# Next band's x units in pairs, a longer x ring, and the position bias at the head of the setup

## Chip, cores and metric

One Trainium2 chip, all 8 cores, each with one half of one image. The time is device microseconds of the slowest core; the cores exchange nothing.

## What is computed

A transformer-like block on x (4, 96, 256, 256), in float32 with an 8-bit part at the end:

```
x = x + Wp( conv5x5_depthwise(V) + window_attention(QK, V) )   with V, QK = 1x1 convolutions of layer_norm(x)
t = tokens(x);  x = t + W2( relu( W1( layer_norm(t) ) ) )      products rounded to fp8 (5 exponent, 2 mantissa bits)
```

The windows are 8 x 8 pixels, shifted by 4; there are three heads of 32. To the scores a bias is added that a small network makes from relative positions: relu(rel @ Wm1 + bm1) @ Wm2 + bm2 (225 different positions, 256 hidden, 3 heads), and at the image's edge a mask.

## The kernel before

A core has 128 rows, cut into four bands of 32. A band has 16 attention steps (UN = 16), each over 8 windows. Before a band can start, its normalised x must be in `win` and its V in `v_own`. This comes in **x units** of four tiles of 128 pixels: 22 a band, 27 for the last one, called the wrap band. A unit passes: load by SP into the ring `xin` (L314); statistics on DVE (`measure`, L780 to L789); one over the deviation on POOL (`rstd`, L968); normalise into the ring `xn` (DVE L795, in the setup also ACT L655); turn on PE (`turn`, L373); copy into `win` on ACT (`store_x`, through L633); value matmuls on PE (`values`, L381, sixteen a unit); copy into `v_own` on ACT (`store_values`, through L633, which is the line of the `copy` helper for all of them).

**Setup.** The first band's 22 units go alone. DVE normalises two tiles of each and ACT the other two. `xin` has 4 slots, `xn` 3. From the fifth unit on, SP issues with each x load two weight loads and two pieces of the convolution matrices (L330, L333, L334; 16 pairs of pieces). The position bias is spread over this stage: `positions` (L403) first; `near(i)` (L410, L411) behind the values of units 0 to 7; ACT's copy of the result at unit 11; `bias` (L419, sixteen matmuls with the 0/1 matrix `pick_s`) at unit 12; on DVE `constants` (L830) behind unit 15, which waits for all weight loads and the bias and makes the table.

**Between bands.** When all values are stored (s_ve) and all outputs of the band have landed (s_st, L283), SP and ACT each issue half of the border copies (`copy_borders`, L280 to L293, 28 DMAs each, 40 for the wrap band), which overwrite `area`. PE makes the first q and k (L446, L448) and the convolution: `from_own` (L480) four groups of channels ahead, then `from_halo` (L490) group by group, each waiting for its border copies; DVE copies the groups (L874). Then all engines meet, SP clears the semaphores, and the steps begin. The first two bands are one hardware loop with a jump at its end; the other two are written out.

**Steps.** Step n does attention n; the projection, sum and feed-forward of earlier steps run two to six steps behind (chunks c0 to c4, `chunks`, L202), so a band has 22 steps. Beside that, step n takes x unit n of the next band: statistics at step n, normalise (DVE alone) at n+1, turn and values at n+2, store of the values at n+3. The steps therefore go on to units + 3: 25 steps, 30 ahead of the wrap band, 22 in the last band. The order within a step is written out by hand on every engine. On PE: scores, q and k, attention with the first feed-forward product (L546, L554), turn of h (L561), **turn of the unit** (bank 6), projection (L578), va (L588), **values of the unit** (bank 5), second product F2 (L604), turn of the sum (L613), turn of the probabilities (L623). On ACT: probabilities, zt, **store of the values**, q, k, three y16 copies, ht, **copy into win**, exp, va, o16. On DVE: scores and row maximum (L903, L910), **statistics** of a chunk and the unit in one `measure`, attention scaled (L930, L932), residual sum (L938), **normalise** (L795), relu (L953), o16's bias (L957). On POOL: subtraction (L1000), `rstd` (L968), convolution added (L1007), normalise of the chunk (L1011, L1017), cast to fp8 (L1023), output sum (L1026). On SP: x load for unit n+2 (L350), the residual load (L358), the store (L361).

## Time and profile before

| | us |
|---|---|
| median of 3 runs | 976.98 (975.14 to 981.26) |
| profiled execution | 976.47 |
| span of its slowest core, core 4 | 974.6 |
| spans of the eight cores | 965.6 to 974.6 |
| PE, DVE, ACT, POOL busy | 822.2, 691.4, 595.9, 577.6 |

The span runs from the first to the last instruction of a core. Busy times are sums over the span, and matmuls overlap, so a busy PE is not a PE at its peak. "L12" is line 12 of the kernel. In the rows a tile's ring number is left out, so `area` and `kept` stand for all the tiles cut from them: `kept<-in_xr` is an x load, `area<-kept,meanvar,small` the normalise, `area<-v_own` a border copy.

### The profile page before, as it was taken

Reading aid. Unit: us, or ns where it says so; the run is one execution under the profiler, and the core shown is the slowest. Engines: PE = TensorE matmul, PEld = TensorE weight load, DVE = VectorE, ACT = ScalarE, POOL = GpSimd, SP = SyncE. Lnnn points to the kernel's source line nnn. Section 1 sums busy time; section 2 is a strip of 40 time slices with the busy share of each in tenths; the row PEclk is TensorE's granted clock in tenths of the full one; section 3 lists DMA queues with packets and bytes.
Section 4 is the critical chain, followed back from the end, with each engine's and each line's share of the span. In section 5 each row is a group of like instructions: output and inputs, shape, how many; then the busy total and the mean of one; then the engine's idle time right before and its main releaser. Section 6 shows DMA issues by size and latency. Waiting matters only on the chain. (4 is left out here: it accounts for less than half of the span.)

```text
span 974.6 us, 34800 instructions; the slowest of 8 cores (965.6 to 974.6 us)
## 1 busy us (share of the span) xinstructions
PE 822.2 (84%) x13965; PEld 636.6 (65%) x13965; DVE 691.4 (71%) x2417; ACT 595.9 (61%) x1220; POOL 577.6 (59%) x517
## 2 busy tenths in 40 slices
PE   5998889999876888999876988999877787799984
PEld 4777666777655766677655866777555674677762
DVE  4471578999881468999982578999976034478886
ACT  3461368898651177989762177988763004679974
POOL 3230156888880047888882047888884001579997
PEclk9999989999877989999979989999976797879996
DMA  6865311121215421112123311112212530001111
GB/s 182 243 194 107 76 37 49 52 75 59 67 58 95 68 73 51 51 51 76 50 74 96 91 54 51 51 51 75 65 61 66 99 77 17 26 25 52 51 51 50
DMA packets 49317, 70.64 MB, mean 72 GB/s; under 512 B 7360, under 2 KB 46984, under 8 KB 49152
## 3 DMA queue, kind: packets, MB, share of 16 engines
q1 hardware_dynamic: 43681, 61.26, 22.8%
q10 hardware_dynamic: 5472, 7.11, 3.2%
q8 instruction: 114, 1.87, 0.8%
q14 instruction: 50, 0.41, 0.1%
HBM read 41.55 MB, written 12.58 MB: 56 GB/s over the span
## 5 line engine op out<-in xcount | busy, mean ns | idle before, releaser
L633 ACT ACTIVATE kept<-ps 64x256 f32<-64x256 f32 (+3 forms) x384 | 187.9, 489 | 198.1 <-issue 117.8
L633 ACT ACTIVATE area<-ps 128x384 f32<-128x384 f32 (+4 forms) x449 | 221.1, 552 | 119.9 <-PE ps L623 51.1
L968 POOL TENSOR_TENSOR small<-small,power 128x4 f32<-128x4 f32 (+3 forms) x109 | 143.6, 1318 | 80.7 <-DVE small L789 77.9
L1000 POOL TENSOR_TENSOR area<-area 128x768 f32<-128x768 f32 x64 | 94.1, 1470 | 87.3 <-DVE area L910 86.9
L795 DVE TENSOR_SCALAR area<-kept,meanvar,small 128x96 f32<-128x96 f32 x315 | 139.4, 496 | 0.3 <-issue 0.3
L874 DVE COPY v_own<-ps 128x476 f32<-128x476 f32 (+2 forms) x58 | 37.9, 656 | 134.7 <-PE ps L490 132.0
L381 PE MATMUL ps<-wv_s,win 97*64 97x96 f32 x1428 | 95.6, 285 | 33.3 <-ACT win L633 29.4
L381 PEld LDWEIGHTS ps<-wv_s,win 97*64 97x64 f32 x1428 | 77.8, 161 | 53.3 <-issue 33.7
L1023 POOL CAST area<-area 128x1536 fp8e5<-128x1536 f16 x64 | 96.7, 1511 | 25.9 <-DVE area L953 25.8
L953 DVE TENSOR_SCALAR area<-area,cols 128x512 f16<-128x512 f16 x192 | 109.9, 625 | 0.3 <-ACT area L633 0.2
L903 DVE TENSOR_TENSOR area<-ps,table 128x384 f32<-128x384 f32 x144 | 66.0, 503 | 55.0 <-PE ps L458 52.6
L546 PEld LDWEIGHTS ps<-kept,area 128*64 128x64 f32 x1536 | 69.6, 145 | 43.4 <-issue 39.5
L546 PE MATMUL ps<-kept,area 128*64 128x66 f32 x1536 | 84.0, 238 | 10.4 <-ACT v_own L633 9.3
L991 POOL MEMSET area<- 1x512 f32 x4 | 2.1, 520 | 147.6 <-SPq L344 147.6
L780 DVE BATCH_NORM_STATS2 stats<-kept 128x6 f32<-128x96 f32 x357 | 65.2, 243 | 33.1 <-DMA kept<-in_xr 32.9
L446 PE MATMUL ps<-win,wqk_s 97*64 97x512 f32 x256 | 76.1, 670 | 10.8 <-issue 4.1
L1007 POOL TENSOR_TENSOR area<-area,v_own 128x384 f32<-128x384 f32 x64 | 77.7, 1214 | 6.1 <-DVE area L932 6.1
L490 PE MATMUL ps<-area,conv_halo 64*64 64x68 f32 (+1 forms) x1536 | 61.8, 233 | 18.2 <-DMA area<-v_own 18.1
L373 PE MATMUL ps<-ident_s,area 128*96 128x128 f32 x357 | 68.4, 323 | 10.2 <-ACT area L655 5.4
L554 PE MATMUL ps<-area,w_s 96*128 96x512 f16 x192 | 76.3, 428 | 0.4 <-DVE area L903 0.4
L633 ACT ACTIVATE v_own<-ps 128x384 f32<-128x384 f32 (+3 forms) x120 | 55.6, 498 | 27.0 <-PE ps L381 27.0
L490 PEld LDWEIGHTS ps<-area,conv_halo 64*64 64x64 f32 x1536 | 55.1, 139 | 22.5 <-DMA area<-v_own 19.6
(75 smaller groups left out, 1578.3 us busy)
## 6 DMA issues: line engine op xcount, KB each, us to landing
kept<-in_xr SPq DMA_DIRECT2D x93, 192.0 KB, 2.7
area<-in_xw SPq DMA_DIRECT2D x64, 192.0 KB, 2.6
out<-area SPq DMA_DIRECT2D x64, 192.0 KB, 1.9
conv_own<-in_own SPq DMA_DIRECT2D x16, 384.0 KB, 5.5
area<-v_own SPq DMA_DIRECT2D x40, 102.0 KB
area<-v_own ACTq DMA_DIRECT2D x40, 102.0 KB
conv_halo<-in_halo SPq DMA_DIRECT2D x16, 192.0 KB, 6.4
area<-v_own SPq DMA_DIRECT2D x60, 25.5 KB
```

The lines of the kernel that those rows point to most:

```text
L381: last = mm(ps[64 * h:64 * h + 64, bank, C * t:C * t + C], normal_x(u, wrap)[:, t, 64 * h:64 * h + 64], wv_s[:], start=True, stop=True)
L446: q = mm(ps[64 * i:64 * i + 64, first, :], wqk_s[:, 64 * i:64 * i + 64], x, start=True, stop=True)
L490: last = mm(out_of(g, k, w), conv_halo[64 * w:64 * w + 64, c0 + k, :], view(area, NB * (c0 + k), 64, (ROW, rows), (1, NB), at=64 * w), sta ...
L546: last = mm(o, pt_s[:, 2 * h + a, 64 * b:64 * b + 64], v_s[back % 2][:, 2 * a + b, :, VH * h:VH * h + VH], start=True, stop=True)
L554: mm(ps[:, bank, :], w1_s[:, 128 * h:128 * h + 128], ht[c3 % 2], start=True, stop=True).then_inc(s_f1, 1)
L633: return nc.scalar.activation(o, i, ACT.Copy, scale=scale)
L795: return v.tensor_scalar(xn[u % XN_RING][:, t, 0:c], xin[u % XIN_RING][:, t, 0:c], meanvar[:, u % 3, 4 + t, 0:1], small[:, u % 3, 2, 4 + t ...
L953: last = v.tensor_scalar(y[:, j, :], y[:, j, :], cols[:, 9 + j:10 + j], 0.0, ALU.add, ALU.max)
L968: gp.tensor_tensor(small[:, k, 2, lo:hi], small[:, k, 1, lo:hi], power[:, lo:hi], ALU.pow).then_inc(s_rl, 1)
L1000: gp.tensor_tensor(pp, pp, rowmax.unsqueeze(2).broadcast_to([128, 12, 64]), ALU.subtract).then_inc(s_sub, 1)
L1007: gp.tensor_tensor(o_s, o_s, conv_tile(back), ALU.add).then_inc(s_oa, 1)
L1023: gp.tensor_copy(z8[c3 % 2], y16[c3 % 2], saturate=False).then_inc(s_z8, 1)
```

## The change

Units 0 to 15 still go one a step. From the sixteenth (u = 16) on, two go in a step: `step_of`, `units_at`. The band's steps become 22, and 25 ahead of the wrap band. The second unit of a pair has its own columns in the statistics tiles (which grow from 8 to 12 columns) and its own PSUM banks: 3 for the turn, 4 for the values, beside 6 and 5. Of units from 16 on with four tiles, DVE normalises tiles 0 and 1 and ACT tiles 2 and 3, with a factor that DVE makes; ACT does its tiles behind va and ahead of o16. `xin` has 6 slots and `xn` 4. SP issues the residual load ahead of the x loads of a step, and an x load as soon as the unit six before it is normalised. PE waits, before group 3 of the convolution (bank 7), for the last o16 copy. In the setup the loads for the positions go ahead; a new `heads()` multiplies the hidden layer for all 225 positions at once, ACT copies it, eight small turns make what near(i) made, ACT copies that, and `bias()` follows the first unit's turn; the pick matrix is loaded behind x unit 1; `constants` comes behind unit 12.

```diff
@@ -35,14 +35,14 @@
 PAD = 32
-AREA = 9792
+AREA, KEPT = 9792, 5680
...
 CHUNK = 24
-XIN_RING, XN_RING, T_RING = 4, 3, 7
+XIN_RING, XN_RING, T_RING = 6, 4, 7
 LAG = 2
-BIAS_AT, PIECE = 12, 6
+CONSTANTS_AT, PIECE = 12, 6
@@ -108,7 +108,8 @@
         cut = cutter(area, AREA)
-        xn = [cut(4 * C).rearrange("p (t c) -> p t c", t=4) for _ in range(XN_RING)]
+        xn = [cut(4 * C).rearrange("p (t c) -> p t c", t=4) for _ in range(XN_RING - 1)]
+        xn.append(keep(4 * C).rearrange("p (t c) -> p t c", t=4))
@@ -232,11 +234,32 @@
-            return STEPS if nxt is None else max(STEPS, units_of(nxt) + 3)
-        def in_range(u, nxt):
-            return nxt is not None and 0 <= u < units_of(nxt)
+            return STEPS if nxt is None else max(STEPS, step_of(units_of(nxt) - 1)[0] + 4)
+        def step_of(u):
+            return (u, 0) if u < UN else (UN + (u - UN) // 2, (u - UN) % 2)
+        def units_at(n, nxt):
+            return [] if nxt is None else [u for u in range(units_of(nxt)) if step_of(u)[0] == n]
+        def columns(u):
+            n, second = step_of(u)
+            return n % 3, 8 if second else 4
+        def whole(u, wrap):
+            return unit_of(u, wrap)[2] == UNIT
+        def shared(u, wrap):
+            return u >= UN and whole(u, wrap)
+        def shared_until(u, wrap):
+            return sum(shared(k, wrap) for k in range(u + 1))
@@ -313,16 +336,19 @@
+            sp.dma_start(rel_s, rel).then_inc(s_positions, 16)
+            sp.dma_start(wm1_s, wm1).then_inc(s_positions, 16)
             load_x(0, 0, False)
-            for dst, src in [(rel_s, rel), (wm1_s, wm1), (wm2_s, wm2), (bm2_s, bm2), (ones_s, ones[:, 0:128])]:
+            for dst, src in [(wm2_s, wm2), (bm2_s, bm2), (ones_s, ones[:, 0:225])]:
...
             load_x(0, 1, False)
+            sp.dma_start(pick_s, pick).then_inc(s_pick, 16)
...
                 load_x(0, u, False)
-            loads = [(pick_s, pick), (masks_s, masks), (w1_f, w1), (w2_f, w2), (b2_f, b2), (cols[:, 3:6], b1),
+            loads = [(masks_s, masks), (w1_f, w1), (w2_f, w2), (b2_f, b2), (cols[:, 3:6], b1),
@@ -346,8 +372,6 @@
                 for n in range(last_step(nxt)):
-                    if n >= 2 and in_range(n + XIN_RING - 2, nxt):
-                        load_x(band + 1, n + XIN_RING - 2, True)
@@ -356,6 +380,13 @@
                         sp.dma_start(flat(t_ring[load % T_RING]), xw[band * UN + load]).then_inc(s_xres[load % 2], 16)
+                    if nxt is not None and n == 0:
+                        loaded = XIN_RING
+                    while nxt is not None and loaded < units_of(nxt) and step_of(loaded - XIN_RING)[0] + 1 <= n:
+                        if shared_until(loaded - XIN_RING, nxt):
+                            sp.wait_ge(s_xna, shared_until(loaded - XIN_RING, nxt))
+                        load_x(band + 1, loaded, True)
+                        loaded += 1
@@ -402,18 +433,27 @@
-            def near(i):
-                o = ps[0:120, 7, 3 * i:3 * i + 3]
+            def heads():
+                o = ps[0:HEADS, 7, 0:225]
+                mm(o, bm2_s, ones_s, start=True, stop=False)
...
                     pe.wait_ge(s_hid_e, k + 1)
-                    mm(o, hid[:, k, 15 * (7 - i):15 * (15 - i)], wm2_s[:, k, :], start=(k == 0), stop=False)
-                mm(o, ones_s[:, 0:120], bm2_s, start=False, stop=True).then_inc(s_near, 1)
+                    last = mm(o, wm2_s[:, k, :], hid[:, k, :], start=False, stop=(k == 1))
+                last.then_inc(s_heads, 1)
+            def near():
+                pe.wait_ge(s_heads_e, 1)
+                for i in range(WS):
+                    last = tp(ps[0:120, 2, HEADS * i:HEADS * i + HEADS], heads_s[:, 15 * (7 - i):15 * (15 - i)],
+                              ident_s[0:HEADS, 0:HEADS])
+                last.then_inc(s_near, 1)
...
                 pe.wait_ge(s_near_e, 1)
-                pe.wait_ge(s_weights, 16 * 11)
+                pe.wait_ge(s_pick, 16)
@@ -421,17 +461,16 @@
             positions()
+            heads()
             pe.wait_ge(s_ident, 16)
+            near()
             first_turn(0)
+            bias()
...
                 first_values(u - 2)
-                if u < 2 + WS:
-                    near(u - 2)
-                if u == BIAS_AT:
-                    bias()
@@ -459,6 +498,8 @@
+            pe.sem_inc(s_o16, UN)
@@ -473,6 +514,8 @@
                     c0, n = groups[g]
+                    if g == 3:
+                        pe.wait_ge(s_o16, UN)
@@ -561,12 +604,14 @@
                         reader[7] = s_ht, c2 + 1
-                    if in_range(n - 2, nxt):
-                        pe.wait_ge(s_xn, n - 1)
-                        free(6)
-                        turn(n - 2, 6, nxt)
-                        reader[6] = s_xh, n - 1
+                    for u, bank in zip(units_at(n - 2, nxt), (6, 3)):
+                        pe.wait_ge(s_xn, u + 1)
+                        if shared(u, nxt):
+                            pe.wait_ge(s_xna, shared_until(u, nxt))
+                        free(bank)
+                        turn(u, bank, nxt)
+                        reader[bank] = s_xh, u + 1
@@ -590,11 +635,11 @@
                         reader[va_bank(n + 1)] = s_vae, n + 2
-                    if in_range(n - 2, nxt):
-                        free(5)
-                        values(n - 2, 5, nxt)
-                        reader[5] = s_ve, n - 1
+                    for u, bank in zip(units_at(n - 2, nxt), (5, 4)):
+                        free(bank)
+                        values(u, bank, nxt)
+                        reader[bank] = s_ve, u + 1
@@ -679,6 +724,10 @@
                 nc.scalar.activation(hid[:, part, :], ps[:, 3 + part, 0:225], ACT.Relu).then_inc(s_hid_e, 1)
+            act.wait_ge(s_heads, 1)
+            copy(heads_s, ps[0:HEADS, 7, 0:225]).then_inc(s_heads_e, 1)
+            act.wait_ge(s_near, 1)
+            copy(near_s, ps[0:120, 2, 0:24]).then_inc(s_near_e, 1)
@@ -688,9 +737,6 @@
                     store_values(k - 3, (k - 3) % 3)
-                if k == BIAS_AT - 1:
-                    act.wait_ge(s_near, WS)
-                    copy(near_s, ps[0:120, 7, 0:24]).then_inc(s_near_e, 1)
@@ -755,6 +801,16 @@
                         last.then_inc(s_vae, 1)
+                    for u in units_at(n - 1, nxt):
+                        if shared(u, nxt):
+                            k, at = columns(u)
+                            act.wait_ge(s_nm, shared_until(u, nxt))
+                            act.wait_ge(s_back, u + 1 - XN_RING)
+                            for t in (2, 3):
+                                last = nc.scalar.activation(xn[u % XN_RING][:, t, :], xin[u % XIN_RING][:, t, :], ACT.Identity,
+                                                            bias=small[:, k, 0, at + t:at + t + 1],
+                                                            scale=small[:, k, 2, at + t:at + t + 1])
+                            last.then_inc(s_xna, 1)
@@ -859,7 +916,7 @@
                 unit(u)
-                if u == BIAS_AT + 3:
+                if u == CONSTANTS_AT:
@@ -914,11 +971,13 @@
                         sources.append((0, t_ring[c1 % T_RING], 4))
-                    if in_range(n, nxt):
-                        dve.wait_ge(s_xin[n % XIN_RING], 16 * (n // XIN_RING + 1))
-                        if n >= 3:
-                            dve.wait_ge(s_xn, n - 2)
-                        sources.append((4, xin[n % XIN_RING], unit_of(n, nxt)[2]))
+                    for u in units_at(n - 3, nxt):
+                        dve.wait_ge(s_xn, u + 1)
+                        if shared(u, nxt):
+                            dve.wait_ge(s_xna, shared_until(u, nxt))
+                    for u in units_at(n, nxt):
+                        dve.wait_ge(s_xin[u % XIN_RING], 16 * (u // XIN_RING + 1))
+                        sources.append((columns(u)[1], xin[u % XIN_RING], unit_of(u, nxt)[2]))
@@ -937,13 +996,16 @@
                                         t_ring[c0 % T_RING], ALU.add).then_inc(s_t, 1)
-                    if in_range(n - 1, nxt):
-                        u = n - 1
-                        dve.wait_ge(s_rl, measured(u, nxt))
+                    for u in units_at(n - 1, nxt):
+                        k, at = columns(u)
+                        dve.wait_ge(s_rl, measured(n - 1, nxt))
+                        if shared(u, nxt):
+                            v.scalar_tensor_tensor(small[:, k, 0, at:at + 4], meanvar[:, k, at:at + 4, 0], -1.0,
+                                                   small[:, k, 2, at:at + 4], ALU.mult, ALU.mult).then_inc(s_nm, 1)
...
                             dve.wait_ge(s_back, u + 1 - XN_RING)
-                        for t in range(unit_of(u, nxt)[2]):
-                            last = normalise(u, t)
+                        for t in range(2 if shared(u, nxt) else unit_of(u, nxt)[2]):
+                            last = normalise(u, t, C, (k, at))
@@ -999,9 +1061,10 @@
                                          ALU.subtract).then_inc(s_sub, 1)
-                    unit = unit_of(n, nxt)[2] if in_range(n, nxt) else 0
-                    if c1 is not None or unit:
-                        rstd(n % 3, 4 if c1 is None else 0, 4 + unit, measured(n, nxt))
+                    units = units_at(n, nxt)
+                    if c1 is not None or units:
+                        rstd(n % 3, 4 if c1 is None else 0, columns(units[-1])[1] + unit_of(units[-1], nxt)[2] if units else 4,
+                             measured(n, nxt))
```

## Rows read from the trace of the kernel before

**Rows 1.** Two stretches, setup and tail: length, busy (count) by engine, clock, DMA.
```profile
core 4: us, PE busy (x) PEld busy (x) DVE busy (x) ACT busy (x) POOL busy (x), PEclk, DMA share, GB/s
34.00:46.00 12.00, 11.47 (x78) 9.58 (x78) 5.48 (x38) 5.26 (x14) 3.19 (x4) 1.00 0.94 281
276.00:286.00 10.00, 8.74 (x70) 6.22 (x71) 7.22 (x26) 4.39 (x11) 9.11 (x9) 0.51 0.26 80
```
**Rows 2.** Groups by form, 0 to 78 us: count, busy us, mean ns, idle before.
```profile
L381 PE MATMUL ps<-wv_s,win 97*64 97x96 f32 x340 | 28.3, 334 | 0.5 <-ACT win L633 0.5
...
L373 PE MATMUL ps<-ident_s,area 128*96 128x128 f32 x85 | 21.3, 398 | 8.8 <-ACT area L655 5.4 <-ACT win L633 3.2
L655 ACT ACTIVATE area<-kept,small 128x96 f32<-128x96 f32 x42 | 17.2, 458 | 17.9 <-DVE small L802 16.1 <-DMA win<-in_ones 1.8
L780 DVE BATCH_NORM_STATS2 stats<-kept 128x6 f32<-128x96 f32 x85 | 15.8, 247 | 29.2 <-DMA kept<-in_xr 29.0 <-DVE table L856 0.2
...
L410 PE MATMUL ps<-area 128*120 128x3 f32 x32 | 7.7, 346 | 0.0
...
L411 PE MATMUL ps<-area 1*120 1x3 f32 x16 | 4.5, 347 | 0.0
...
L419 PE MATMUL ps<-area 120*64 120x24 f32 x32 | 3.2, 281 | 0.0
```
**Rows 3.** Timeline of the setup: start us, duration us, instruction, idle before.
```profile
5.02 1.86 PE L403 MATMUL ps<-area 3*128 3x225 f32 x4 [5.02 <-DMA area<-in_ones]
...
10.05 1.06 PE L373 MATMUL ps<-ident_s,area 128*96 128x128 f32 x4 [3.17 <-ACT area L655]
...
57.77 1.55 PE L381 MATMUL ps<-wv_s,win 97*64 97x96 f32 x16
```
**Rows 4.** DMA issues by line, whole span: count, KB each, median us to landing.
```profile
out<-area SPq DMA_DIRECT2D x64, 192.0 KB, 1.9
conv_own<-in_own SPq DMA_DIRECT2D x16, 384.0 KB, 5.5
...
conv_halo<-in_halo SPq DMA_DIRECT2D x16, 192.0 KB, 6.4
```
**Rows 5.** Timeline at the setup's end, border copies and first halo matmuls.
```profile
78.07 23.47 SPq L288 DMA_DIRECT2D area<-v_own  x28
...
87.04 1.05 PE L490 MATMUL ps<-area,conv_halo 64*64 64x68 f32 x28 [3.23 <-DMA area<-v_own]
```
**Rows 6.** Timeline between bands 0 and 1.
```profile
293.91 0.93 POOL L1026 TENSOR_TENSOR area<-area 128x384 f32<-128x384 f32 x1 [0.59 <-DVE area L957]
...
297.96 0.54 ACT L633 ACTIVATE v_own<-ps 128x384 f32<-128x384 f32 x1 [1.12 <-PE ps L381]
298.52 29.19 SPq L288 DMA_DIRECT2D area<-v_own  x28
301.85 28.02 ACTq L288 DMA_DIRECT2D area<-v_own  x28
312.32 1.05 PE L490 MATMUL ps<-area,conv_halo 64*64 64x68 f32 x28 [2.26 <-DMA area<-v_own]
```
**Rows 7.** Timeline of tail steps 18 to 21 of band 0.
```profile
276.88 1.66 POOL L968 TENSOR_TENSOR small<-small,power 128x8 f32<-128x8 f32 x1
...
290.68 0.59 ACT L633 ACTIVATE win<-ps 96x512 f32<-96x512 f32 x1
...
291.41 0.88 PE L381 MATMUL ps<-wv_s,win 97*64 97x96 f32 x16 [1.12 <-ACT win L633]
```
**Rows 8.** Timeline between bands 1 and 2.
```profile
518.21 0.93 POOL L1026 TENSOR_TENSOR area<-area 128x384 f32<-128x384 f32 x1 [0.59 <-DVE area L957]
...
522.82 23.34 SPq L288 DMA_DIRECT2D area<-v_own  x28
```
**Rows 9.** Timeline ahead of the wrap band.
```profile
736.43 0.36 DVE L957 TENSOR_TENSOR area<-area,b_s 128x384 f16<-128x384 f16 x1
...
757.30 38.45 SPq L288 DMA_DIRECT2D area<-v_own  x40
```

50 lines of the change are left out of this document (26 added, 24 removed).

## The prediction

> **What bounds the kernel now.** I read the page first: over the whole span no engine is full, so the shares say nothing by themselves, and I went by stages. The times of the first and last instruction of each stage (timeline) cut the span into a setup (0 to 78.1 us, when the first border copies leave, [rows 5]), four bands, and between two bands a seam: the next band's x units that are not yet through, then the border copies and the convolution. The table by stage shows what the setup and two tails look like [rows 1]; the groups by form give the setup's prices [rows 2]; the start of the setup stands in [rows 3]; the loads' sizes in [rows 4], the three seams and a tail step in [rows 6 to 9].
>
> In the setup PE is busy nearly all the time (11.47 of 12 us in a middle stretch) while the DMA engines are at 0.94 [rows 1]: two near-bounds at once. PE's matmuls there are at the lower level of its clock: sixteen value matmuls take 1.55 us [rows 3] where the same sixteen take 0.88 us in a late tail step [rows 7]. DVE sits 29.0 us waiting for x [rows 2]. Everything behind the setup waits for its last stored value, so its end moves the whole rest.
>
> In a seam the border copies need two things: all values stored (s_ve) and all outputs of the band landed (s_st), since they write over the area. In the seam of bands 0 and 1 the last output is added at 293.91 + 0.93 = 294.84, the last value is stored at 298.50, SP starts at 298.52 and ACT, which has the loop's jump in its way, at 301.85 [rows 6]. In the seam of bands 1 and 2 the sum is ready at 519.14 and the copies leave at 522.82 [rows 8]. In the wrap band's seam (27 units) the last o16 is at 736.43, and the copies leave only at 757.30: 20.9 us in which there is nothing but x units, one a step [rows 9].
>
> **The setup.** Removed from PE's stream: eight near(i), 16 matmuls and 8 bias matmuls, 7.7 + 4.5 = 12.2 us [rows 2], each between the values of one unit and the turn of the next. Moved whole: the 16 pick matmuls, 3.2 us [rows 2]. Added: heads(), three matmuls over 225 columns; two such take 1.86 us [rows 3], so 2.8 us; a copy of ACT of about 0.4 us; eight small turns, between 0.12 and 0.48 us each (L410's 16 matmuls with weights as wide take 7.7/16 = 0.48 [rows 2]; a turn is one pass, so between a quarter and all of it), I take 0.24, 1.9 us; a second copy, 0.2 us. All of it now stands before ACT's first normalise. The hidden layer is stored at about 7.3 us (5.02 + 1.86 and a Relu [rows 3]); heads ends near 9.7, the copy near 10.1, the turns near 12.1, the copy near 12.4, ACT's two tiles (2 x 0.458 us, overlapping [rows 2]) near 13.3. The first turn moves from 10.05 [rows 3] to 13.4: 3.4 us late, and nothing hides it. The turn is 1.1, bias() 3.2, the second turn 1.1: PE is at unit 2 near 18.7. The pick load (480 KB) goes ahead of the ones row and of x 2 to 5, 1.8 us at 281 GB/s [rows 1], but x 2 is not wanted before 18 us. From unit 2 on there are 19.25 full turns of 1.06 us and 21.25 full values of 1.55 us left at the lower clock [rows 3]: 53.3 us, then 0.6 us for the last store (0.54 [rows 6]). The end is 72.6 us instead of 78.1: 5.5 us won with PE at the lower clock throughout. The other end is DMA: each unit from the sixth on brings one x load (as large as an output, 192 KB) and 384 + 192 KB of convolution matrices [rows 4], 0.79 MB, 2.8 us at 281 GB/s; sixteen of them from 13.3 us end at 58.3 us, the last unit needs some 4 us more: 62 us, 16 us won. Before, PE came to the higher clock only for the last units. For a stream without small matmuls I take the middle, shaded to the slow end because the slowest of eight cores counts: an end at 69 us, **9 us won**; 5 and 16 stay as bounds. The longer ring costs nothing: the six loads are issued two units ahead of the matrices, which takes DVE's 29.0 us of waiting off. The constants (about 3.4 us on DVE) come three units earlier; DVE waits for PE anyway; the weights that they wait for are ten loads, issued with units 6 to 10.
>
> *A rule on the clock.* In the setup PE is busy 11.47 of 12 us [rows 1], and late in it, at 57.77 us, sixteen value matmuls still take the 1.55 us of the 1.2 GHz level [rows 3]. The Trainium skill, "TensorE: Matmul & The Clock Gate" (Part 1: The HAM clock gate), has it that "the default state is throttled, and activity releases the throttle". By this rule a denser stream would run at 2.4 GHz for most of the setup, which would end where the loads allow, at 62 us; by the row it ends at 72.6. The trace of before leans to the row.
>
> **The paired steps.** Units from the sixteenth on go two a step. Per step with a pair, from rows:
> - DVE: four more statistics (0.25 each [rows 2]), four aggregates, about 1.3 us, and two operations on four columns; the normalising stays at four tiles. POOL's rstd grows by four columns: eight take 1.66 us [rows 7], so at most 0.8 more, in proportion; POOL is nearly full in step 18 (9.11 of 10 us [rows 1]), and I count 0.5 us.
> - PE: one more turn (1.06) and one more set of values (1.55 at the lower clock, 0.88 at the higher [rows 3, 7]). The second turn lies beside ACT's copy of the first unit (0.59 [rows 7]).
> - ACT: one more copy into win (0.59 [rows 7]), one more into v_own (0.54 [rows 6]), four normalising tiles, 4 x 0.458 = 1.8 us [rows 2]. These stand before the o16 copy, but PE is then at two sets of values (2 x 0.88 at best) and F2, which covers most of them; where that cover is gone they cost up to 1.8.
>
> On the path (turn, copy, values, F2, o16, DVE's bias, next step) I count the second values and the second store: 0.88 + 0.54 = 1.4 us at the higher clock, 1.55 + 0.25 + 0.54 = 2.3 at the lower. Bounds: 0.9 (values alone) and 5.6 (1.06 + 0.59 + 1.55 + 0.54 + 1.8, all in series). The clock is mixed (0.51 between 276 and 286 us [rows 1]), so d = 1.8 us a paired step. Step 17 adds 0.5 only, and step 21 of a plain band loses turn, copy and values before the last F2: -1.4 us.
>
> *Plain seams.* The last store moves by 0.5 + 3 x 1.8 - 1.4 = 4.5 us later, while s_ve, now ready with step 21's first copies, drops out as the releaser. What is late next is the last output's landing: 1.9 us from issue [rows 4] and 0.5 us for the wait and the issue. Seam 1-2: 519.14 + 4.5 + 2.4 = 526.0 against 522.82: **3 us lost**. Seam 0-1: SP now takes its own loop jump (3.3 us, as ACT from 298.50 to 301.85 [rows 6]) behind its last store, start near 303; ACT began at 301.85 before, and its late start held the first halo back (312.32, 10.5 us behind ACT's start [rows 6], against 9.0 us in the setup's seam, 78.07 to 87.04 [rows 5]), which a common start gives back: **0**.
>
> *Wrap seam.* Steps 22 to 29 shrink to 22 to 24. Up to the last o16 it adds 0.5 + 4 x 1.8 = 7.7 us; behind it a pair (two turns 2.1, two values 3.1), a unit of one tile (about 2) and stores, some 6.5 us in place of 20.9. 20.9 - 6.5 - 7.7: **6.5 us won**.
>
> *The rest.* In steps 0 to 15 the same operations run. The band's first residual load goes behind six x loads instead of four, about 1 us, and is used two steps later. The new wait of PE on s_o16 at group 3 asks for a copy that ends before three groups of matmuls are over; behind it stand only the remaining groups. If it were late, DVE would wait for the groups. XN_RING 4 takes no wait away that the trace shows in a band.
>
> Sum: -9 + 0 + 3 - 6.5 = -12.5 us against the profiled execution's 976.5 us (0.05% under the median of 976.98, so no correction): **964 us**. About 1% either way (9.8 us) is what a measurement of this kernel can tell from no change.
>
> **Rivals.** With setup gain g, all seams give 10 d - 21.6 (three paired steps in each of two plain bands, four in the wrap band; fixed parts -5.5, -2.2 and -13.9), so the total is 10 d - 21.6 - g.
> A. PE comes to the higher clock early in the setup, and it ends where DMA allows, g = 16; d stays. -19.6 us: 957 us. For it: the eight groups of tiny matmuls that broke the stream are gone. Against it: the stretch from 34 to 46 us is dense, and PE is slow well behind it [rows 1, 3]. 0.2.
> B. The pairs give back what the steps save: d = 2.6 (lower clock in every paired step, part of ACT's tiles uncovered), g = 5. About -1 us: 976 us. Here the change does not shorten the tails at all, it makes steps fewer and longer. For it: clock 0.51 from 276 to 286 us [rows 1]; POOL and ACT have chains of their own. 0.17.
> C. Slower: in each paired step the second unit goes in series behind the first, on ACT, whose queue holds both copies, four tiles and then o16. It decides above d = 3.1 us; at d = 5.6 it gives +25: 1002 us. Against it: second units have their own banks (3 and 4), and PE's values cover ACT. 0.06.
> The forecast, 957 to 972 us, has 0.57. The range takes in A with d = 1.3 (-25 us, 952) and B: 953 to 978 us. Under 967 us: two thirds of the forecast and A, 0.58; within 1%: the rest of the forecast and nearly all of B, 0.35; slower 0.07.
>
> **What would show it.** The first turn near 13.4 us; the copies after the setup leaving near 69 us (A: 62; B: 73), with DVE's wait for x nearly gone; the spacing of the setup's turns 2.6 us, then under 2. Paired steps of the tail longer than before by about 1.8 us; in both plain seams the last output's landing, not a value, as what the copies wait for; in the wrap seam some 14 us less between the last o16 and the copies. Wrong would be: a setup end above 75 us, paired steps of over 8 us, or steady steps that change their length.

## The result, and the profile after

The changed kernel takes 963.96 us (median of 4 runs, 962.68 to 966.9), the kernel before 977.01 us beside it: a ratio of 0.9865, 95% interval 0.9824 to 0.9906. Timed again on another chip it was 959.98 us against 976.38, 0.9833 (0.9804 to 0.9861). So it is faster by 1.3 to 1.7%, and the forecast of 964 us is met. Its steps are not all met, and most of what follows is about that. The profiled execution took 962.68 us; the views below are of it, and of core 4 where rows of before are of core 4.

To compare stages core by core I took from each core's timeline the first border copy of each seam and the first row maximum of each band, and the mean of the eight differences, in us (the last two columns are what lies behind the wrap band's copies, and the mean span):

```
                 setup  copies,  band 0  copies,  band 1  copies,  wrap    last    mean
                        conv             conv             conv     band    part    span
before            79.9   35.6    183.4    40.5    184.2    35.3    199.0   211.7   969.6
after             77.1   35.6    184.6    35.7    183.6    37.4    187.7   212.8   954.5
after, 2nd chip   75.0   36.0    185.4    35.7    184.0    37.3    189.1   212.8   955.2
forecast, after   70.9   35.6    187.9    36.0    187.2   35.3    192.5
```

The last row applies the prediction's terms to the row of before. Such stages are given for the experiments too, but for e6, in whose profile the die of cores 0 to 3 ran at a lower clock. A mean scatters by about 1 us between profiles of the same code: five profiles (the change twice, e1, e2 and e11) share the change's setup and gave 77.1, 75.0, 75.4, 75.4 and 74.9, mean 75.6. The sum came out, but the setup gave 4.3 us in place of 9, seam 0-1 some 3 in place of 0, and the wrap band 10 to 11 in place of 6.5.

**The setup.** The table by stage of core 4 after the change; first column the stretch, then busy time and count by engine, clock, DMA share and GB/s:

```profile
core 4: us, PE busy (x) PEld busy (x) DVE busy (x) ACT busy (x) POOL busy (x), PEclk, DMA share, GB/s
0.00:12.00 12.00, 5.23 (x18) 2.46 (x18) 3.21 (x25) 2.54 (x5) 4.50 (x11) 1.00 0.53 130
12.00:24.00 12.00, 10.43 (x83) 8.35 (x83) 8.77 (x63) 6.14 (x15) 4.67 (x5) 1.00 0.78 210
24.00:36.00 12.00, 7.78 (x85) 5.82 (x84) 4.32 (x30) 7.79 (x21) 3.08 (x3) 0.77 0.67 171
36.00:48.00 12.00, 6.42 (x54) 4.87 (x56) 7.55 (x52) 5.30 (x12) 3.22 (x3) 0.52 0.97 267
48.00:60.00 12.00, 8.04 (x96) 6.06 (x92) 8.88 (x63) 8.62 (x22) 5.13 (x5) 0.86 1.02 314
60.00:78.00 18.00, 14.44 (x153) 11.05 (x152) 7.22 (x50) 11.28 (x26) 4.10 (x4) 0.72 0.34 112
```

PE was the full engine of [rows 1]; here it is busy 52.3 of the 78 us (the sum of the column), and from 36 to 60 us it is the DMA engines that are full. The timeline of PE, core 4 (start, duration, instruction, idle before and its releaser):

```profile
9.08 0.93 PE L449 MATMUL ps<-ident_s,area 3*120 3x3 f32 x8 [0.53 <-ACT area L678]
13.40 1.06 PE L404 MATMUL ps<-ident_s,area 128*96 128x128 f32 x4 [3.39 <-ACT area L700]
14.39 3.21 PE L459 MATMUL ps<-area 120*64 120x24 f32 x32
...
23.95 0.88 PE L412 MATMUL ps<-wv_s,win 97*64 97x96 f32 x16
...
33.20 1.55 PE L412 MATMUL ps<-wv_s,win 97*64 97x96 f32 x16
38.27 1.06 PE L404 MATMUL ps<-ident_s,area 128*96 128x128 f32 x4 [3.52 <-ACT win L678]
39.27 1.55 PE L412 MATMUL ps<-wv_s,win 97*64 97x96 f32 x16
...
54.41 0.88 PE L412 MATMUL ps<-wv_s,win 97*64 97x96 f32 x16
```

The first turn starts at 13.40 us, the time that was worked out, but for another reason. The eight small turns are over at 10.01 us (9.08 + 0.93), where 12.1 was forecast. What the first turn then waits for is ACT's normalise, and that waits for the ones row of `win`. The first line is of core 4 after the change, the second of core 4 in e4 below, which has no `heads()` and no small turns ahead of its first turn:

```profile
12.43 0.82 ACT L700 ACTIVATE area<-kept,small 128x96 f32<-128x96 f32 x2 [2.19 <-DMA win<-in_ones]
```

```profile
11.81 0.83 ACT L692 ACTIVATE area<-kept,small 128x96 f32<-128x96 f32 x2 [5.20 <-DMA win<-in_ones]
```

In the mean of the cores the first turn comes at 13.5 and 13.3 us in the change's two profiles, at 13.5 in e4 and 13.3 in e8, both without the new work at the head, and at 10.6 before. So the later start belongs to the order of the loads. The one load that is new ahead of the ones row is the pick matrix; no run moves it alone, so that it is the cause is argued.

PE reaches the 2.4 GHz level at 23.95 us (0.88 us for sixteen value matmuls), far earlier than before, but does not stay there: it is back at 1.55 us at 33.20, at 0.88 again from 54.41 to 62.92 and at 1.55 from 65.59 to 70.89. And it waits: 3.5 us ahead of the turn at 38.27 us. What it waits for stands in the waits of DVE, 0 to 78 us, and two of these in DVE's timeline:

```profile
DVE stats L836 <- DMA kept<-in_xr: 25.4, 14, 4.8
```

```profile
35.59 0.74 DVE L836 BATCH_NORM_STATS2 stats<-kept 128x6 f32<-128x96 f32 x4 [4.31 <-DMA kept<-in_xr]
41.43 0.74 DVE L836 BATCH_NORM_STATS2 stats<-kept 128x6 f32<-128x96 f32 x4 [4.08 <-DMA kept<-in_xr]
```

25.4 us in 14 waits for x, where it was 29.0 [rows 2]: not "nearly gone". The x load of each unit stands in SP's queue with 0.58 MB of convolution matrices, and the queue has holes of its own. SP's timeline, core 4, and the same core in 2 us stretches:

```profile
20.13 3.19 SPq L359 DMA_DIRECT2D conv_own<-in_own  x1
...
25.41 1.99 SPq L356 DMA_DIRECT2D wp_s<-in_wp  x1
27.44 3.27 SPq L359 DMA_DIRECT2D conv_own<-in_own  x1
...
31.28 0.37 SPq L337 DMA_DIRECT2D kept<-in_xr  x1
```

```profile
26.00:28.00 2.00, 1.66 (x23) 1.35 (x24) 1.29 (x10) 2.00 (x7) 0.84 (x1) 1.00 0.78 182
28.00:30.00 2.00, 0.88 (x10) 0.54 (x9) 0.47 (x3) 2.00 (x7) 0.18 (x1) 1.00 0.10 33
30.00:32.00 2.00, 1.87 (x20) 1.39 (x18) 1.25 (x10) 1.29 (x5) 0.88 (x1) 0.61 0.39 48
```

An issue takes 0.43 us as a rule. One here takes 3.2 us and two in a row take 2 and 3.3 us, and the DMA engines run nearly dry behind the two (share 0.10, then 0.39). From 16.6 to 47.5 us an x load took 7.7 us from issue to landing (median of eleven).

**Seam 0-1**, core 4: last sum, both queues' copies, first halo matmuls.

```profile
295.50 0.91 POOL L1089 TENSOR_TENSOR area<-area 128x384 f32<-128x384 f32 x1 [1.15 <-DVE area L1019]
300.53 12.20 SPq L311 DMA_DIRECT2D area<-v_own  x15
300.55 12.02 ACTq L311 DMA_DIRECT2D area<-v_own  x14
...
309.89 1.50 PE L533 MATMUL ps<-area,conv_halo 64*64 64x68 f32 x28 [4.16 <-DMA area<-v_own]
```

ACT no longer starts 3.3 us behind SP [rows 6] but with it, and the first halo matmul comes 9.4 us behind the common start, where it came 10.5 us behind ACT's and 13.8 behind SP's.

**Seam 1-2**, core 4:

```profile
514.78 0.95 ACT L678 ACTIVATE v_own<-ps 128x384 f32<-128x384 f32 x2
...
517.42 0.91 POOL L1089 TENSOR_TENSOR area<-area 128x384 f32<-128x384 f32 x1 [1.15 <-DVE area L1019]
...
520.40 10.35 SPq L311 DMA_DIRECT2D area<-v_own  x12
520.42 9.87 ACTq L311 DMA_DIRECT2D area<-v_own  x11
```

The last values are stored at 515.7 us; the copies leave 4.7 us later and 2.1 us behind the last sum. An output lands 1.9 us (median) behind its issue [rows 4], so they wait for the last output's landing, no longer for a value [rows 8].

**Wrap band**, core 4:

```profile
740.63 0.36 DVE L1019 TENSOR_TENSOR area<-area,b_s 128x384 f16<-128x384 f16 x1 [1.07 <-ACT area L678]
...
742.04 1.54 PE L412 MATMUL ps<-wv_s,win 97*64 97x96 f32 x32 [1.09 <-ACT win L678]
...
745.23 5.13 SPq L311 DMA_DIRECT2D area<-v_own  x6
```

4.6 us from the last o16 to the copies, where it was 20.9 [rows 9]; a pair's 32 value matmuls take 1.54 us here, the higher level.

The tail as a whole is best read from the o16 instructions (the bias addition of DVE, one for each step). In us, mean of the eight cores: from the o16 of step 16 to that of step 21, and from there to the copies.

```
                       band 0           band 1           wrap band
                       steps  to copies steps  to copies steps  to copies
before                 25.3   5.2       25.1   5.6       25.3   20.4
after                  27.2   4.1       27.0   3.5       29.2    4.7
after, 2nd chip        27.6   4.5       27.3   3.5       29.8    4.9
single units (below)   25.4   4.9       25.1   5.1       25.3   20.7
```

### The profile page after: what moved, and what is told of

It reads as the page before. It is cut to its first block and busy times, and to the rows that moved or that the text cites. A ratio compares the mean times of both kernels' runs of the same rounds, so it can differ in the third digit from the quotient of the medians.

```text
span 960.9 us, 34745 instructions; the slowest of 8 cores (945.6 to 960.9 us)
## 1 busy us (share of the span) xinstructions
PE 790.8 (82%) x13931; PEld 614.1 (64%) x13931; DVE 683.1 (71%) x2384; ACT 609.9 (63%) x1265; POOL 571.1 (59%) x506
## 5 line engine op out<-in xcount | busy, mean ns | idle before, releaser
L1030 POOL TENSOR_TENSOR small<-small,power 128x4 f32<-128x4 f32 (+4 forms) x98 | 136.6, 1394 | 75.7 <-DVE small L845 73.5
L1015 DVE TENSOR_SCALAR area<-area,cols 128x512 f16<-128x512 f16 x192 | 112.7, 638 | 2.7 <-ACT area L678 2.3
L1086 POOL CAST area<-area 128x1536 fp8e5<-128x1536 f16 x64 | 96.5, 1508 | 27.2 <-DVE area L1015 27.1
L412 PE MATMUL ps<-wv_s,win 97*64 97x96 f32 x1428 | 84.8, 267 | 23.6 <-ACT win L678 20.3
L412 PEld LDWEIGHTS ps<-wv_s,win 97*64 97x64 f32 x1428 | 70.7, 150 | 39.3 <-issue 28.1
L852 DVE TENSOR_SCALAR area<-kept,meanvar,small 128x96 f32<-128x96 f32 x205 | 93.9, 507 | 0.0
L533 PE MATMUL ps<-area,conv_halo 64*64 64x68 f32 (+1 forms) x1536 | 63.8, 238 | 27.4 <-DMA area<-v_own 27.4
L533 PEld LDWEIGHTS ps<-area,conv_halo 64*64 64x64 f32 x1536 | 57.2, 143 | 31.6 <-DMA area<-v_own 28.7
L597 PE MATMUL ps<-area,w_s 96*128 96x512 f16 x192 | 72.0, 403 | 0.9 <-DVE area L997 0.5
L658 PE MATMUL ps<-ident_s,area 128*96 128x128 f32 x256 | 42.0, 288 | 28.0 <-POOL area L1070 27.2
L1089 POOL TENSOR_TENSOR area<-area 128x384 f32<-128x384 f32 x64 | 58.3, 911 | 10.7 <-DVE area L1019 10.7
```

The lines of the kernel that those rows point to most:

```text
L412: last = mm(ps[64 * h:64 * h + 64, bank, C * t:C * t + C], normal_x(u, wrap)[:, t, 64 * h:64 * h + 64], wv_s[:], start=True, stop=True)
L533: last = mm(out_of(g, k, w), conv_halo[64 * w:64 * w + 64, c0 + k, :], view(area, NB * (c0 + k), 64, (ROW, rows), (1, NB), at=64 * w), sta ...
L597: mm(ps[:, bank, :], w1_s[:, 128 * h:128 * h + 128], ht[c3 % 2], start=True, stop=True).then_inc(s_f1, 1)
L852: return v.tensor_scalar(xn[u % XN_RING][:, t, 0:c], xin[u % XIN_RING][:, t, 0:c], meanvar[:, k, at + t, 0:1], small[:, k, 2, at + t:at + ...
L1015: last = v.tensor_scalar(y[:, j, :], y[:, j, :], cols[:, 9 + j:10 + j], 0.0, ALU.add, ALU.max)
L1030: gp.tensor_tensor(small[:, k, 2, lo:hi], small[:, k, 1, lo:hi], power[:, lo:hi], ALU.pow).then_inc(s_rl, 1)
```

## The experiments

Each was made from the changed kernel, and no kernel leaves out a part of the computation. The stages are means over the cores, as above.

**e1, one unit a step: what the pairs do.** The ring, the fourth xn slot and the new setup stay.

```
-            return (u, 0) if u < UN else (UN + (u - UN) // 2, (u - UN) % 2)
+            return u, 0
```

> The changed kernel with one unit a step (ACT still shares the normalising from unit 16 on). Theory P (the pairs make the gain of the bands): the stretch from the wrap seam's preceding meeting to its border copies goes back from 187.7 to about 199 us (mean over the cores), the convolution stage between bands 0 and 1 from 35.7 to about 40 us, the setup stays at 77 us; about 974 us in all. Rival R (longer rings and the sharing make it): those stretches stay near 188 and 36 us and the time near 964 us.

975.78 us, ratio 0.9978 (0.9948 to 1.0008): without the pairs nothing that can be measured is left of the gain in time. The stages: setup 75.4, seam 0-1 40.2, seam 1-2 37.8, wrap band 198.8. So the wrap band's 11 us and seam 0-1's 4.5 belong to the pairs, and the longer stage of seam 1-2 does not. The setup's 4 us are in this profile's stages too (mean span 967.2 against 969.6); the slowest core shows little of them. The seam 0-1 of core 4:

```profile
292.29 0.54 ACT L678 ACTIVATE v_own<-ps 128x384 f32<-128x384 f32 x1 [1.12 <-PE ps L412]
292.85 13.34 SPq L311 DMA_DIRECT2D area<-v_own  x15
295.47 10.72 ACTq L311 DMA_DIRECT2D area<-v_own  x11
```

ACT stores the last value itself, so the queue that has to jump to the next band is also the one that does the last piece of work, and its copies leave 2.6 us behind SP's. With pairs the last value is stored ahead of the last output's sum, and both queues start 4.1 us behind that sum (295.50 + 0.91 to 300.53 above), 2 us more than at seam 1-2. That these 2 us are the rest of a jump that both make while the last output is under way is argued, not shown.

**e2, pairs normalised by DVE alone: what ACT's half is worth.**

```
-            return u >= UN and whole(u, wrap)
+            return False
```

> The changed kernel with DVE normalising all four tiles of every unit, ACT none. It prices the sharing. If ACT's queue is the path in a paired step (the four tiles stand before o16), taking them away saves up to 1.8 us a pair and the wrap stretch goes from 187.7 to about 182 us. If DVE is the path, four more DVE tiles a pair (about 1.1 to 1.3 us) make it about 192 us and the plain bands' steps 2 to 3 us longer each. My theory is the first half way: PE's two sets of values cover ACT, so within 2 us of 187.7; in all 962 to 968 us.

966.19 us, 0.9866 (0.9805 to 0.9928). Steps 16 to 21 take 28.5, 28.7 and 31.3 us instead of 27.2, 27.0 and 29.2: the shared form is worth 1 to 2 us a tail (the change's second profile taken in), 3 to 6 us in all by the stages. In time that is within the scatter (964 and 960 us in the change's two comparisons).

**e5, x ring of four under pairs.**

```
-XIN_RING, XN_RING, T_RING = 6, 4, 7
+XIN_RING, XN_RING, T_RING = 4, 4, 7
```

> The changed kernel with four xin slots in place of six (XN_RING 4, pairs and setup order kept). Theory D: x loads lose their lead of two units over the convolution pieces, so DVE waits longer for x and the setup ends 2 to 5 us later (79 to 82 us mean). In the bands, units come one to two steps ahead all the same: no change of more than 1 us, except that paired steps may wait for the second load of a pair (up to 2 us a paired step). Rival: no change anywhere, since the bytes ahead of the last unit are the same.

976.9 us, 0.9983 (0.9949 to 1.0017): the whole gain is gone. Steps 16 to 21 take 30.8, 30.7 and 33.4 us, 3.6 to 4.2 longer each, and the setup ends at 81.2. Behind the setup, core 4's DVE waits 13.2 us for x in 11 waits, against 2.4 in 3. SP and DVE in a paired step, core 4:

```profile
273.47 0.33 SPq L337 DMA_DIRECT2D kept<-in_xr  x1
275.97 0.74 DVE L836 BATCH_NORM_STATS2 stats<-area 128x6 f32<-128x96 f32 x4 [1.62 <-DMA kept<-in_xr]
...
280.70 1.05 SPq L337 DMA_DIRECT2D kept<-in_xr  x2
284.20 0.74 DVE L836 BATCH_NORM_STATS2 stats<-area 128x6 f32<-128x96 f32 x4 [1.69 <-DMA kept<-in_xr]
```

A pair takes two slots at once. With four slots its loads go out in the step in which they are wanted, and DVE, whose queue holds the residual's statistics behind the same wait, stands for 1.6 us.

**e9, ring of four and one unit a step.** Both edits, e1's and e5's.

> The change with one unit a step everywhere and with the x ring of four: what is left is the order of the position bias in the setup and the fourth xn slot. With pairs, the ring of four cost 5 us in band 0, 4 in band 1 and in the wrap band and 4 in the setup. Theory that only pairs need the longer ring: bands as with the ring of six (183.7, 183.4 and 198.8 us in the mean of the cores from first step to copies), the setup alone 4 us later (79 to 81 us), 977 to 981 us. Rival, the ring of four costs in every tail: bands at 187 to 189 us, 985 us or more.

979.64 us, 1.0035 (1.0009 to 1.006), setup 80.9, bands 183.5, 183.6 and 198.8. As the first theory has it: outside the setup only pairs need the longer ring. The mean span is 970.8 us, the same as e5's: with a ring of four the pairs win nothing in the span. And with the bias ahead of the first turn the setup ends at 80.9 us, and at 81.2 in e5, against 79.9 before, whose first turn came 2.6 us earlier (10.6 against 13.2 us).

**e10, three xn slots.**

```
-XIN_RING, XN_RING, T_RING = 6, 4, 7
+XIN_RING, XN_RING, T_RING = 6, 3, 7
```

> The changed kernel with three xn slots instead of four. In a paired step two units are normalised, and the slot of the second is free only when a turn of the step before has been read. Theory that the fourth slot carries nothing, since turns of step n are over before step n+1 normalises: within 2 us of the changed kernel, 962 to 966 us. Rival, the fourth slot is what lets DVE and ACT normalise ahead of PE: about 1.5 us in each of ten paired steps and more in the setup, 975 us or more.

960.13 us, 0.9831 (0.9799 to 0.9862), every stage within 1.4 us of the changed kernel's. The fourth slot carries nothing.

**e11, pairs in the wrap band only.** `step_of` and `columns` take `nxt` as well, and `shared` holds for the wrap band only, so that DVE alone normalises in the plain bands:

```
-            return (u, 0) if u < UN else (UN + (u - UN) // 2, (u - UN) % 2)
+            return (u, 0) if u < UN or not nxt else (UN + (u - UN) // 2, (u - UN) % 2)
```

> Pairs only in the wrap band's units; the two plain bands take one unit a step, as before. Prediction's own terms: pairs in the plain bands are worth 0 at seam 0-1 and cost 3 us at seam 1-2, so this version is 3 us faster than the changed kernel, 961 us. Reading of the profiles: with one unit a step (the run with single units) the stage of the copies and the convolution of seam 0-1 was 40.2 us against 35.7 with pairs, band 0 0.9 us shorter, and seam 1-2 the same on both sides, so this version is 3 to 4 us slower than the changed kernel, 967 to 968 us, and its wrap band stays at 188 us.

964.82 us, 0.9887 (0.9845 to 0.9929). By time neither side is told apart, since the interval spans 8 us. By the stages the reading of the profiles holds: seam 0-1 takes 40.2 us again, seam 1-2 37.2 as with pairs, band 1 183.9, wrap band 187.8; mean span 957.3 against 954.5. Pairs in plain bands gain 3 us, all at seam 0-1, and cost nothing at seam 1-2.

**e4, the position bias where it was.** `near(i)` and `bias()` go back behind the first units' turns, the constants behind unit 15; rings, pairs and the new order of the loads stay.

```
-            heads()
...
-            near()
             first_turn(0)
-            bias()
...
+                if u < 2 + WS:
+                    near(u - 2)
+                if u == CONSTANTS_AT:
+                    bias()
```

> The changed kernel with the position bias spread over the setup as before (heads and the small turns out, near(i) and bias back in their old places, the constants behind unit 15), rings and pairs kept. Theory D (the setup now waits for x behind 15 MB of loads at about 300 GB/s, so PE's stream is not its bound): the setup ends within 2 us of 77.1 (mean over the cores), perhaps earlier, since the first turn comes 3.5 us earlier and conv pieces start earlier. Theory E (PE's stream bounds it, as predicted): 5 us or more later, 82 us.

959.07 us, 0.9788 (0.9715 to 0.9861): not slower than the change. The setup ends at 78.4 us, 2.8 later than with the bias first, which is nearer theory D by the number. But PE is what is full, as theory E has it; core 4:

```profile
24.00:36.00 12.00, 12.00 (x76) 9.99 (x73) 4.71 (x34) 7.47 (x20) 2.61 (x3) 1.00 0.60 184
36.00:48.00 12.00, 12.00 (x81) 10.07 (x81) 6.11 (x43) 5.21 (x13) 4.11 (x4) 1.00 1.01 301
48.00:60.00 12.00, 12.00 (x109) 10.01 (x109) 6.08 (x41) 5.27 (x14) 2.19 (x2) 1.00 1.00 307
```

On every core PE is busy 34.2 to 36.0 of these 36 us, against 21 to 28 in the change's two profiles. No loss shows in the time: the intervals are too wide to tell 3 us, and the stages behind the setup are together 874.3 us here (875.4 in e8) against 877.4 to 880.2 in the five profiles with pairs in all bands, shared tiles, the bias first and a ring of six or seven (the change twice, e7, e10, e12). The mean span is 952.7 us against 954.5 and 955.2 in the change, and 952.3 in e8 against 951.1 in e7. So in the change's own order of loads the bias at the head wins nothing as a whole, and with late pieces about 1 us; why the later stages differ is open (see the end of the next section).

**e6 and e7, where the convolution matrices stand in SP's queue.** e6 issues four of the sixteen pairs of pieces right behind the first six x loads and the rest one a unit. e7 holds them back:

```
-                c, n = PIECE * (u - XIN_RING), PIECE
-                if c < C:
...
+                if u >= 10:
+                    load_piece(u - 10)
+                if u == UNITS - 1:
+                    for k in range(12, C // PIECE):
+                        load_piece(k)
```

> The changed kernel with four of the sixteen pairs of convolution pieces issued at once behind x unit 5, before anything is normalised; the others one a unit from there. The same bytes, started earlier. Theory D (total bytes bound the setup, and the first 14 us leave the DMA engines half idle): the last unit's x arrives 4 to 5 us earlier and the setup ends near 73 us (mean, 77.1 before the edit). Theory H (what counts is how many bytes stand ahead of each x load in the queue): units 6 to 9 come later by up to 8 us, and the setup's end is the same or later.

> The changed kernel with the convolution pieces one a unit from unit 10 on and the last four behind unit 21. Theory H: the x loads go through at once, DVE hardly waits for x, PE's stream is the bound, and the last value is stored at 62 to 70 us; the pieces then land near 70 us or later and the convolution's start may wait for them. Theory D: all bytes end later, since the queue is empty until unit 10; the first convolution matmul comes no earlier than in the changed kernel (about 78 us).

e6: 963.26 us, 0.9869 (0.98 to 0.9938), no change in the time. On cores 4 to 7 its setup ends at 79.8 us, where the same cores gave 74.6 to 76.9 in the five profiles that share the change's setup: not earlier but later, as theory H has it. e7: 956.3 us, 0.9795 (0.9726 to 0.9863), setup end 72.4, 3.2 us earlier. The order of the loads moves the setup's end by more than half of the 5.5 us that the prediction had found in PE's stream. Not all of theory H came: DVE still waits 21.0 us for x in 12 waits (core 4), the DMA engines are at a share of 1.00 and 0.99 from 36 to 60 us, and the last x lands at 63.0 us, where it was 66.7 in the change (means of the cores).

**e8, e7 with the bias where it was.** Both edits.

> The position bias goes back to where it was before the change (spread over the first units, the constants behind unit 15), and the pieces of the convolution matrices are loaded one a unit from unit 10 on, the last four behind the last x unit. Loads theory: the setup waits for the x units, which share the DMA engines with 0.58 MB of pieces a unit; with the pieces behind them the setup ended 4.7 us earlier (72.4 against 77.1 us in the mean of the cores), and where the bias stands costs nothing (78.4 against 77.1). The two together then give a setup end of 70 to 73 us and 952 to 957 us for the kernel. Stream theory: once the loads no longer bound the setup, PE's stream does, and the 12.2 us of small matmuls that go back into it show in full or in half: setup end 76 to 82 us, 960 to 966 us.

961.43 us, 0.9859 (0.9823 to 0.9895), setup end 76.9. The stream theory is the one met. The table by stage of core 4, and its value matmuls:

```profile
24.00:36.00 12.00, 12.00 (x76) 9.99 (x73) 5.44 (x38) 7.48 (x20) 3.63 (x4) 1.00 0.57 143
36.00:48.00 12.00, 12.00 (x81) 10.07 (x81) 5.40 (x39) 5.21 (x13) 3.08 (x3) 1.00 0.99 280
48.00:60.00 12.00, 12.00 (x109) 10.01 (x109) 6.08 (x41) 5.27 (x14) 2.20 (x2) 1.00 0.96 258
```

```profile
36.80 1.55 PE L419 MATMUL ps<-wv_s,win 97*64 97x96 f32 x16
...
48.44 1.55 PE L419 MATMUL ps<-wv_s,win 97*64 97x96 f32 x16
...
58.88 1.55 PE L419 MATMUL ps<-wv_s,win 97*64 97x96 f32 x16
```

With the small matmuls in the stream, PE is busy in every one of 36 us, at 1.2 GHz to 60 us: the stream is the bound, here as in e4, whatever the order of the loads. In the change's own setup it is not, by the table of stages above. The setup's end by both choices, with a ring of six:

```
                       pieces from unit 6   pieces from unit 10
bias spread (as was)         78.4                 76.9
bias first (change)          75.6                 72.4
gain of bias first            2.8                  4.5
```

All but the 75.6 are of one profile each, so a difference between the two columns of 1 or 2 us is near the scatter. With a ring of four the setup ends at 79.9 (before, bias spread) and 81 (e5, e9, bias first); with the bias first the ring of six is worth 5.4 us. What it is worth with the bias spread can't be read off as cleanly (78.4 against 79.9), since before starts its first turn 2.9 us earlier. The picture that fits all of them: with the bias spread PE's stream is full and the loads matter little; with it first the loads are the bound, and both a longer ring and a better order of the loads pay.

**e12, e7 with a ring of seven** (and three xn slots, whose place it takes).

> Late pieces (one a unit from unit 10 on) with an x ring of seven and three xn slots, where the run with late pieces had six and four; three slots cost nothing when tried alone. Theory that x arrives late because the DMA engines are full (share 0.98 to 1.01 from 36 to 60 us there): one more slot only lengthens the queue, setup 71 to 74 us in the mean of the cores, bands unchanged, 954 to 958 us. Rival, the ring is still too short, as it was with four (setup 4 us and each band 4 to 5 us longer than with six): setup under 71 us, bands 1 to 2 us shorter each, 948 to 952 us.

956.95 us, 0.9788 (0.9751 to 0.9825), setup 72.0, bands 185.1, 184.2 and 187.7. The DMA engines are full there (share 0.99 and 1.00 from 36 to 60 us, core 4), as in the change: more slots only lengthen the queue.

**e13, the change once more, beside e12.**

> The changed kernel once more, unaltered, on the same chip as the run above, as its control: 962 to 966 us if late pieces are what makes the difference between 956 and 964 us; 956 to 959 us if that difference was one between chips. Its stages against the first profile of the same code show how far a stage's mean scatters without any edit (the setup lay between 74.9 and 77.1 us in four profiles that share its code).

959.98 us, 0.9833 (0.9804 to 0.9861). Part of the distance between 964 and 956 us was one between comparisons. Late pieces are 3 us better on the same chip, 956.95 against 959.98, which is the setup's 3 us (72.0 against 75.0); the intervals of the two ratios overlap, so a gain of e7 and e12 over the change is likely and is shown in the stages only. Over the kernel before both are faster by 2.1%.

## Why the prediction came out, and where it did not

**The setup: -9 us forecast, -4.3 measured, outside its bounds of 5 to 16.** Two steps failed, and a third gave its number by luck. The first is "the longer ring costs nothing ... which takes DVE's 29.0 us of waiting off". 25.4 us of it stayed. Yet this edit, costed as a side matter, carries the stage: with the bias first the setup ends at 81 us with four slots and at 75.6 with six. The second is the lower end itself. It was taken that PE's stream at the lower clock ends at 72.6 and the loads at 62, so any end had to be at or before 72.6. But 62 us counted every load at 281 GB/s from 13.3 us on, all down at 58.3; the run had 171 GB/s from 24 to 36 us, with the engines at a share of 0.10 from 28 to 30 us behind two long issues, and the last x load landed at 66.7 us (mean of the cores). Each stream was bounded as if it ran alone, and the unit needs both: x late, then PE late. The third is the later start of 3.4 us, "and nothing hides it": the first turn came at 13.40 us, but the small work at the head was done at 10.01, and e4 and e8 start as late without it. The pick load had been set aside, since x 2 is not wanted before 18 us; the ones row behind it, for which ACT's first normalise waits, was left out. That the small matmuls cost something was right in kind: 2.8 us in the change's own order of loads, 4.5 with x ahead of the pieces, out of 12.2 in the stream, between kernels whose first turns come at the same time.

**The clock** (rival A) came in part: PE was at 0.88 us for sixteen values from 23.95 us and again from 54.41 us, at 1.55 us for most of the time between, and the setup ended at 77.6 us on this core, not at 62, since PE waited. The rule weighed in the prediction (the Trainium skill, "TensorE: Matmul & The Clock Gate", Part 1) says that activity releases the throttle. The runs don't show it as a matter of a denser stream: the densest of them, e8 with 12.00 of 12 us busy from 24 to 60 us, stayed at 1.55 us for sixteen values to 59 us, and the change's rose at 23.95 us, in a stretch with 10.43 of 12 us busy. The row weighed there was the better guide for a dense stream. Why it rose when it did stays open.

**The paired step: d = 1.8 us forecast, about 1.0 measured.** From step 16 to 21 the plain bands are 1.9 us longer: 0.5 + 3d - 1.4 = 1.9 gives d = 0.93; the wrap band's 3.9 us give 0.5 + 4d, d = 0.85; the second profile 1.1 and 1.0. This is the low bound of the prediction (0.9, one more set of values). It is a mean that takes the terms for steps 17 and 21 as given. From o16 to o16, band 0, mean of the cores, in us:

```
to the o16 of step      17     18     19     20     21
before                 4.99   6.24   6.21   4.74   3.07
after                  6.00   7.37   6.15   5.60   2.07
added                   1.0    1.1   -0.1    0.9   -1.0
forecast                0.5    1.8    1.8    1.8   -1.4
```

The paired steps themselves add 0.6 us on average, and step 17 costs twice its 0.5. What was mis-sized is the second store and the clock: sixteen values take 0.94, 0.91 and 0.90 us in the three tails (112, 112 and 144 matmuls in 6.56, 6.38 and 8.13 us), near the higher level's 0.88. A paired step of core 4, band 0:

```profile
276.79 2.83 PE L412 MATMUL ps<-wv_s,win 97*64 97x96 f32 x32 [0.32 <-ACT win L678]
...
278.26 0.81 ACT L810 ACTIVATE kept<-kept,small 128x96 f32<-128x96 f32 x2
...
280.73 0.49 ACT L678 ACTIVATE area<-ps 128x384 f16<-128x384 f32 x1 [1.66 <-PE ps L649]
```

ACT is through with its four tiles at 279.07 us and waits 1.66 us for F2 (L649) before o16: the tiles are covered, as taken. In steps 18 and 19 of both plain bands ACT waits there on all eight cores, for 0.45 to 1.82 us. In step 17, where PE has one set of values, it waits on none, so there the tiles may be what the step's extra 0.5 us is; that is argued. The stores of the pair's values start at 281.12 us, behind o16, and so not on its path. Left to DVE, ACT's tiles cost 1 to 2 us a tail.

**The seams** follow from the one size. Their mechanisms came as forecast: at seam 1-2 a landing is what the copies wait for; at seam 0-1 both queues start together, and the stage of copies and convolution, which the forecast took from 40.5 to 36.0, is 35.7 us. With d = 1 in place of 1.8 the last store is 2.1 us late instead of 4.5, so by the prediction's own sum seam 0-1 gains 2.4 us instead of 0 (3 to 4 measured), seam 1-2 loses 0.8 instead of 3 (band 1 is within 0.6 us of before), and the wrap band gains 9.9 (20.9 - 6.5 - 4.5; 10 to 11 measured: what is left behind its last o16 took 4.7 us, not 6.5).

**What fell out by luck.** 10d - 21.6 with d = 1 is -11.6 where the forecast had -3.6, and the setup was 4.7 short: the errors are of opposite sign, 8 us one way and 5 the other. The seams and the paired steps rest on the right mechanisms with one size wrong; the setup's forecast had the wrong bound. That the sum met 964 us is luck. The range was said to take in 952 us, and began at 953. Rival B (d = 2.6) and rival C (above d = 3.1) did not come; e5 shows what it takes to get near B, d = 2.2 (30.7 - 25.1 = 0.5 + 3d - 1.4), with x late in each paired step.

**Open.** The copies and convolution of seam 1-2 take 37.4 us instead of 35.3 in the change, in e1 37.8 without pairs, in e4 35.7 and in e8 and e9 36.2. It goes with where the position bias stands: 35.3, 35.7 and 36.2 us in the three kernels that spread it over the setup, 36.8 to 37.8 in those that have it first, but for e9 (36.2, single units, ring of four). They are part of the 3 us by which the stages behind the setup are longer with the bias first. How an edit of the setup reaches a stage 440 us later is not explained. Nor is the reason of the long issues in SP's queue.

## What to carry to other kernels

Where two streams feed one pipeline, and both are near full in the same stretch, the end is later than either bound alone; ask in which order the one's pieces stand in the queue of the other, and try the order before removing work. A ring must be counted in what one step takes at once: making steps twice as wide with the same ring gave back all that the wider steps had won. A wait that all queues share is a good place for fixed costs such as a loop's jump: the same 3 us were on the path when one queue did the last piece of work itself, and, but for some 2 us, off it when the last event was a transfer. And a time that comes out as forecast does not show its cause: the first turn at 13.40 us looked like a hit until two kernels without the new work started as late.

## What the runs showed of the hardware

An issue of SP is not always 0.43 us. On cores 4 and 7 of before, after, e1, e4, e5, e7 and e8 two issues in a row, the load of wp_s and the one behind it (in before that of wva_s and the one behind it), took 2.0 to 4.7 and 2.7 to 4.1 us, whether the second was the 28th, the 31st, the 32nd or the 34th issue of the queue; in the change the DMA engines fell to a share of 0.10 meanwhile. In every run but before the 12th issue, an x load at 5.0 to 5.5 us, took 2.6 to 4.0 us on all cores. The clock column can read 1.00 while matmuls run at the lower level (e8 above, [rows 1, 3]): durations of one shape tell the level.
